# Patterns of a choice for all token tiles in one operation, numbered by GpSimd, and twelve places in the expert loop

### Which function is being tuned?

```
scores = softmax(x @ gate_w.T)                       # 2048 tokens, 64 experts
topk_w, topk_ids = top_k(scores, 6)
topk_w = topk_w / (sum(topk_w) + 1e-20)
routed = sum over the 6 chosen experts e of topk_w[e] *
         ((silu(x @ Wg[e].T) * (x @ Wu[e].T)) @ Wd[e].T)   # inner width 176
shared = (silu(x @ Sg.T) * (x @ Su.T)) @ Sd.T              # inner width 352
y = x0 + routed + shared    # x is x0 normalised over its width
```

### What does the change do?

In route, the six splits of places into tile and cell become one on all 96 columns (`split_slots`). The two patterns of a choice are now each one DVE operation over all 16 token tiles, with the token tile as the innermost dimension: `at_cell` of 128x128x16 and `at_tile` of 128x159x16, as comparisons of two fp16 tensors. The comparison no longer multiplies by the token number; POOL does that in place, one product of 128x128x16 fp16 per choice, and no longer makes any `at_tile`. `turn_back` reads slices of both patterns with a step of 16 elements. DVE's order is new, and `turn_back(k)` waits for POOL's product and DVE's `at_tile`.

In experts, the rows `x`, the shares and the results `y` get L = 12 buffers each; the weights keep R = 6. POOL fetches 11 tiles ahead instead of 5. The sequencers' loops have twelve tile bodies and 11 rounds. The register with the last row's number for `put` is set once before the loop.

```diff
-FLIGHT = 6
+FLIGHT = 12
 # route
-        iota_b = s.sbuf("iota_b", [P, P], F16)
-        token = s.sbuf("token", [P, NTT])
+        iota_b = s.sbuf("iota_b", [P, P, NTT], F16)
+        token = s.sbuf("token", [P, NTT], F16)
...
             for k in range(TOP):
-                if on_pool(k):
-                    pool.wait_ge(split_done, k + 1)
-                    for i in range(NTT):
-                        ins = pool.tensor_scalar(at_tile[:, k, i, :], iota_a[:, :], tile_f[:, k, i:i + 1], None,
-                                                 ALU.is_equal)
-                    ins.then_inc(pool_tiles_set, 1)
+                pool.wait_ge(cells_set, k + 1)
+                pool.tensor_tensor(at_cell[:, k, :, :], at_cell[:, k, :, :],
+                                   token[:, :].unsqueeze(1).to_broadcast([P, P, NTT]), ALU.mult)\
+                    .then_inc(numbers_set, 1)
...
             def turn_back(k):
-                pe.wait_ge(cells_set, k + 1)
-                pe.wait_ge(pool_tiles_set if on_pool(k) else tiles_set,
-                           pool_before(k) + 1 if on_pool(k) else k - pool_before(k) + 1)
+                pe.wait_ge(numbers_set, k + 1)
+                pe.wait_ge(tiles_set, k + 1)
                 for i in range(NTT):
-                    ins = pe.matmul(ps_place(k), at_cell[:, k, i, :], at_tile[:, k, i, :],
+                    ins = pe.matmul(ps_place(k), at_cell[:, k, :, i], at_tile[:, k, :, i],
...
-            def mark_cells(k):
-                for i in range(NTT):
-                    ins = dve.tensor_scalar(at_cell[:, k, i, :], iota_b[:, :], cell_f[:, k, i:i + 1],
-                                            token[:, i:i + 1], ALU.is_equal, ALU.mult)
-                ins.then_inc(cells_set, 1)
-            def mark_tiles(k):
...
+            def mark(k):
+                dve.tensor_tensor(at_cell[:, k, :, :], iota_b[:, :, :],
+                                  cell_f[:, k, :].unsqueeze(1).to_broadcast([P, P, NTT]), ALU.is_equal)\
+                    .then_inc(cells_set, 1)
+                dve.tensor_tensor(at_tile[:, k, :, :], iota_a[:, :, :],
+                                  tile_f[:, k, :].unsqueeze(1).to_broadcast([P, NTILE, NTT]), ALU.is_equal)\
+                    .then_inc(tiles_set, 1)
...
             pick(0)
             mul(2, 1)
-            mark_cells(0)
             pick(1)
+            pick(2)
             mul(2, 2)
-            mark_cells(1)
+            pick(3)
+            pick(4)
             mul(3, 0)
-            pick(2)
-            mark_cells(2)
+            pick(5)
+            split_slots()
+            mark(0)
             mul(3, 1)
-            pick(3)
-            mark_cells(3)
+            mark(1)
+            mark(2)
             mul(3, 2)
-            pick(4)
-            mark_cells(4)
-            mark_tiles(2)
-            pick(5)
-            mark_cells(5)
-            mark_tiles(5)
+            mark(3)
+            mark(4)
+            mark(5)
             for k in range(TOP):
                 fold(k)
 # experts
-    R = FLIGHT
+    R = 6
     G = 3
+    L = FLIGHT
-        x = [s.sbuf(f"x{z}", [P, ROW]) for z in range(R)]
+        x = [s.sbuf(f"x{z}", [P, ROW]) for z in range(L)]
...
-        y = [s.sbuf(f"y{z}", [P, D]) for z in range(R)]
+        y = [s.sbuf(f"y{z}", [P, D]) for z in range(L)]
...
-            for n in range(R - 1):
+            last_row = pool.to_reg(PART_ROWS - 1)
+            for n in range(L - 1):
                 fetch(n)
             for n in range(NTILE):
-                fetch(n + R - 1)
+                fetch(n + L - 1)
                 put(n)
```

More of the change, by code:

```diff
@@ L1596, in experts @@
         cells = [s.sbuf(f"cells{z}", [1, G], I32) for z in range(R // G)]
-        x = [s.sbuf(f"x{z}", [P, ROW]) for z in range(R)]
+        x = [s.sbuf(f"x{z}", [P, ROW]) for z in range(L)]
         picked = s.sbuf("picked", [P, TOP])
-        share = [s.sbuf(f"share{z}", [P, 1]) for z in range(R)]
+        share = [s.sbuf(f"share{z}", [P, 1]) for z in range(L)]
         wgu = [s.sbuf(f"wgu{z}", [P, KD, 2 * FE]) for z in range(R)]
@@ L1624, in experts @@
         y_copied = s.sem("y_copied")
-        y_placed = [s.sem(f"y_placed{z}") for z in range(R)]
+        y_placed = [s.sem(f"y_placed{z}") for z in range(L)]
         shared_out = s.sem("shared_out")
@@ L1633, in __init__ @@
                 self.t, self.c = t, c
-                self.n = t * R + c
+                self.n = t * L + c
                 self.slot, self.bank = c % R, c % G
-                self.turn = t + c // R
+                self.turn = t * (L // R) + c // R
+                self.flight, self.trip = c % L, t + c // L
             def plus(self, d):
@@ L1642, in exists @@
                 return not isinstance(self.n, int) or 0 <= self.n < NTILE
-        TURNS = NTILE // R
+        TURNS = NTILE // L
         def loop(eng, body):
-            for u in range(-2, R):
+            for u in range(-2, L):
                 body(Tile(0, u))
-            with eng.Fori(1, TURNS - 2) as t:
-                for c in range(R):
+            with eng.Fori(1, TURNS - 1) as t:
+                for c in range(L):
                     body(Tile(t, c))
-            for u in range((TURNS - 2) * R, NTILE + 1):
+            for u in range((TURNS - 1) * L, NTILE + 1):
                 body(Tile(0, u))
@@ L1685, in _ @@
             sp.wait_ge(cells_loaded[0], 16)
-            for u in range(R):
-                step(Tile(0, u), True)
+            for u in range(L):
+                step(Tile(0, u), u < R)
             with sp.Fori(1, TURNS - 1) as t:
-                for c in range(R):
+                for c in range(L):
                     step(Tile(t, c), False)
-            for u in range((TURNS - 1) * R, NTILE):
+            for u in range((TURNS - 1) * L, NTILE):
                 step(Tile(0, u), False, u + R - G + 1 < NTILE)
@@ L1699, in turn_x @@
                 wait(pe, xt_ready, u.n)
-                pe.wait_ge(x_loaded[u.slot], 16 * (u.turn + 1))
+                pe.wait_ge(x_loaded[u.flight], 16 * (u.trip + 1))
                 for k in range(KD):
-                    ins = pe.transpose(ps_x[:, k * P:(k + 1) * P], x[u.slot][:, k:D:KD], ident[:, :])
+                    ins = pe.transpose(ps_x[:, k * P:(k + 1) * P], x[u.flight][:, k:D:KD], ident[:, :])
                 ins.then_inc(x_turned, 1)
@@ L1793, in copy_y @@
                 dve.wait_ge(y_done, u.n + 1)
-                if u.plus(-R).exists():
-                    dve.wait_ge(y_placed[u.slot], 16 * u.turn)
-                dve.tensor_scalar(y[u.slot][:, :], ps_y[:, u.bank, 0:D], share[u.slot][:, 0:1], None, ALU.mult)\
+                if u.plus(-L).exists():
+                    dve.wait_ge(y_placed[u.flight], 16 * u.trip)
+                dve.tensor_scalar(y[u.flight][:, :], ps_y[:, u.bank, 0:D], share[u.flight][:, 0:1], None, ALU.mult)\
                     .then_inc(y_copied, 1)
@@ L1802, in take_share @@
                     return
-                dve.wait_ge(x_loaded[u.slot], 16 * (u.turn + 1))
-                dve.scalar_tensor_tensor(out=picked[:, :], in0=x[u.slot][:, ROW_ID:ROW_ID + TOP],
-                                         scalar=owner[:, bass.ds(u.n, 1)], in1=x[u.slot][:, ROW_W:ROW_W + TOP],
-                                         op0=ALU.is_equal, op1=ALU.mult, accum_out=share[u.slot][:, :])\
+                dve.wait_ge(x_loaded[u.flight], 16 * (u.trip + 1))
+                dve.scalar_tensor_tensor(out=picked[:, :], in0=x[u.flight][:, ROW_ID:ROW_ID + TOP],
+                                         scalar=owner[:, bass.ds(u.n, 1)], in1=x[u.flight][:, ROW_W:ROW_W + TOP],
+                                         op0=ALU.is_equal, op1=ALU.mult, accum_out=share[u.flight][:, :])\
                     .then_inc(shared_out, 1)
```

64 lines of the change are left out of this document (28 added, 36 removed).

### Where does the old version spend its time?

How to read it: one execution, slowest core, us unless ns; L and a number is a source line. 1 busy time by engine, 2 the same in 40 slices (tenths; PEclk the granted TensorE clock), 3 DMA queues, 4 the chain that set the end, 5 groups by cost and what they waited for, 6 DMA issues and landing times. The chain is left out here.

```text
span 1584.8 us, 23113 instructions
## 1 busy us (share of the span) xinstructions
PE 1296.5 (82%) x6092; PEld 913.2 (58%) x6092; DVE 782.7 (49%) x2105; ACT 378.4 (24%) x746; POOL 501.6 (32%) x602
## 2 busy tenths in 40 slices
PE   3859999748799999976999679668888888888960
PEld 2435555436588888843555455446666666666640
DVE  6746666277613121153544357954444444444437
ACT  1205555423312111021333221112111111121110
POOL 0042222342200000001000202946666666666640
PEclk9959999888999999988999889879999999999985
DMA  3698887221000000036543202068888788888749
GB/s 110 222 181 115 122 118 113 81 66 63 28 1 1 0 0 1 0 132 205 142 130 101 74 30 59 1 195 261 257 260 243 237 251 255 254 258 248 229 138 337
DMA packets 151178, 218.57 MB, mean 138 GB/s; under 512 B 43974, under 2 KB 80826, under 8 KB 151111
## 3 DMA queue, kind: packets, MB, share of 16 engines
q1 hardware_dynamic: 123175, 170.41, 40.3%
q0 software_dynamic: 15264, 34.78, 7.8%
q10 hardware_dynamic: 12672, 12.58, 2.3%
HBM read 173.11 MB, written 52.50 MB: 142 GB/s over the span
## 5 line engine op out<-in xcount | busy, mean ns | idle before, releaser
L1713 PE MATMUL experts_ps_gu<-experts_wgu,experts_xt 128*128 128x352 f32 x636 | 218.9, 467 | 1.9 <-DMA experts_wgu<-L_ffn_w_gate_up 1.4
L701 DVE TENSOR_REDUCE att_mx<-att_ps 128x1 f32<-128x512 f32 (+3 forms) x240 | 151.7, 654 | 133.2 <-PE att_ps L568 66.5
L1840 POOL DMA_INDIRECT y_parts<-experts_y,moe_target x159 | 161.6, 1016 | 127.1 <-DVE experts_picked L1804 57.0
L564 PE MATMUL att_ps<-att_ks,att_qs 96*128 96x512 f32 (+4 forms) x384 | 157.1, 475 | 30.6 <-DMA att_ks<-k_parts 27.7
L1834 POOL DMA_INDIRECT experts_x<-x_rows,moe_source x159 | 157.2, 989 | 61.4 <-issue 41.9
L1734 PE MATMUL experts_ps_y<-experts_wd,experts_ht 96*128 96x256 f32 x636 | 167.0, 385 | 0.0
L1756 ACT ACTIVATE experts_xt<-experts_ps_x 128x256 f32<-128x256 f32 x159 | 60.9, 383 | 416.4 <-PE experts_ps_x L1702 410.9
L661 ACT ACTIVATE att_pt<-att_ps 128x1024 f32<-128x1024 f32 (+3 forms) x160 | 121.8, 765 | 133.2 <-PE att_ps L586 132.4
L1713 PEld LDWEIGHTS experts_ps_gu<-experts_wgu,experts_xt 128*128 128x128 f32 x636 | 121.6, 193 | 47.2 <-DMA experts_wgu<-L_ffn_w_gate_up 3.1
L564 PEld LDWEIGHTS att_ps<-att_ks,att_qs 96*128 96x128 f32 (+1 forms) x384 | 78.3, 207 | 94.4 <-issue 61.6
L1702 PE MATMUL experts_ps_x<-all_ident,experts_x 128*128 128x128 f32 x318 | 72.2, 309 | 66.7 <-DMA experts_x<-x_rows,moe_source 66.0
(11 more groups left out here) (213 smaller groups left out, 2080.4 us busy)
## 6 DMA issues: line engine op xcount, KB each, us to landing
experts_wgu<-L_ffn_w_gate_up SPq DMA_DIRECT2D x159, 352.0 KB, 4.1
experts_wd<-L_ffn_w_down SPq DMA_DIRECT2D x159, 176.0 KB
att_qs<-q_parts SPq DMA_DIRECT2D x112, 128.0 KB, 3.5
att_ks<-k_parts SPq DMA_DIRECT2D x112, 128.0 KB, 5.3
combine_got<-y_parts ACTq DMA_DIRECT2D x24, 512.0 KB, 8.9
q_parts<-qkv_hi SPq DMA_DIRECT2D x8, 512.0 KB, 2.9
q_parts<-qkv_lo SPq DMA_DIRECT2D x8, 512.0 KB, 3.7
k_parts<-qkv_hi SPq DMA_DIRECT2D x8, 512.0 KB, 2.9
```

The costliest lines, as they stand in the source:

```text
L564: ins = pe.matmul(out, qs[a][z][0:rows_a, h, i * P:(i + 1) * P], ks[a][z][0:rows_a, h, 0:width(i)], start=a == 0, stop=a == last_part and ...
L701: dve.tensor_reduce(mx[:, hs[0]:hs[-1] + 1, i], ps_1[:, (u.c * ng + g) % 2, 0:len(hs) * width(i)] .rearrange("p (h w) -> p h w", h=len(hs) ...
L1713: ins = pe.matmul(ps_gu[:, u.bank, 0:2 * FE], xt[:, u.bank, k, :], wgu[u.slot][:, k, :], start=k == 0, stop=k == KD - 1)
L1840: pool.indirect_dma_start(out=parts_dram[:, :], out_offset=bass.IndirectOffsetOnAxis(ap=target[:, n:n + 1], axis=0), in_=y[n % R][:, :], i ...
```

### How long did it take before?

| | us |
|---|---|
| median of three runs (1586.62 to 1592.08) | 1591.05 |
| profiled execution, its own time | 1586.48 |
| its span from the first to the last instruction | 1584.8 |
| mean granted clock of PE, as a share of full speed | 0.929 |
| busy: PE / DVE / POOL / ACT | 1296.5 / 782.7 / 501.6 / 378.4 |

### What did the forecast say?

It took late gathers to bound the expert loop, and DVE and POOL together route. From the profiled 1586.5 us, 56.7 gained in the loop and 7 lost in route gave 1536.8, put at 1538; range 1513 to 1574.

### What happened to the run time?

New time over old: 0.9716, so faster.

The changed kernel takes 1546.05 us (median of 4 runs, 1545.07 to 1548.76) against 1591.57 for the kernel before beside it: a ratio of 0.9716, 95% interval 0.9682 to 0.975, so 45 us less. The forecast was 1538, its range 1513 to 1574. The profiled execution of after took 1548.76 us with a span of 1547.0.

What follows compares the result with a forecast made beforehand.

Steps and rivals of the forecast that it cites:

- A tile at 2.70: Expert loop: with twelve places a tile falls from 3.06 to 2.70 us, a gain of 56.7 us.
- three limits that don't overlap perfectly: Expert loop: PE at 2.50 us a tile, POOL at 2.61 and DMA at 2.62 to 2.67 together give 2.70.
- The ends at 2.88 and 3.06: Expert loop: DMA gains half of the way (2.88 us a tile, gain 28) or nothing (gain 0).
- The register at nothing: Expert loop: setting put's bounds register once gains nothing, at most 0.1 us a tile where POOL is the bound.
- Comparisons at 1.23 and 1.48: Route on DVE: a mark's two fp16 comparisons take 1.23 + 1.48 us at the fast rate, 5.1 at the slow one.
- DVE and GpSimd exclude each other: Route: comparisons and POOL's product can't run side by side; a choice costs 2.7 + 4.5 = 7.2 us, six 43.2.
- Route's loss of 7: Route: its end comes near 1045.5 against 1038.45 now, so it loses 7 us.
- The sentence on `mul(3, 2)`: Route: queued behind marks, it lets PE's down(3) start near 1014 and end near 1021, well before the last product.
- Half of it: Rival: DMA doesn't reach 0.97, a tile takes 2.88, gain 28; with a slow route 1579 us; chance 0.22.
- already bound: Rival: DMA already bounds the loop, a tile stays at 3.06 and route's loss stands alone: 1600 us; chance 0.08.
- all of it: Rival: POOL's 2.61 is the pace, a gain of 71, and route is even: 1515 us; chance 0.13, it or near it.
- The 1558 for a slow route alone: Within a rival: total time in us if only route's comparisons or products are slow, without slow DMA.

Runs made afterwards that it cites:

- experts_only: The route of before with the experts of after (twelve places, register set once): 1530.3 us, 0.9594 of before.
- small_wd: The route of before and the twelve places, with 16 of wd's 88 rows loaded from the seventh tile on: 1509.6 us, one run.
- register_only: The kernel before with one edit, the last row's number for put set in a register once before the loop: 1567.6 us, 0.983 of before.
- tile_contig: The whole change, but at_tile laid out as [16, 159] instead of [159, 16]: 1533.4 us, one run.
- mul_early: The whole change, but mul(3, 2) moved ahead of mark(1) on DVE: 1537.1 us, one run; route 67.7 us.

### Why was the prediction right, and where it was not?

It was right in direction and size. From profile to profile, 1536.8 was forecast and 1548.76 came. The 12 us are: the loop 427.9 for 426.6 (+1.3), route +13.9 for +7 (+6.9), route's start at 981.47 for 976.42 (+5.0), and the rest -1.2. The start belongs to no step: over the profiles of this study the first pick lies between 975.5 and 982.6, whichever route a kernel has.

- **A tile at 2.70.** Right: 2.71, and 2.70 in `experts_only`. So was the mechanism: the gathers' wait gone, the weights late next, DMA at 0.96 (over 0.93 had been named), and `small_wd` shows that DMA is the bound. The lead too: about 5 and 20 us were worked out, 4.8 and 18.9 came. The reason given for 2.70, three limits that don't overlap perfectly, is not what the runs show. There is one limit: from the fourth tile on after takes 2.67 us a tile, which is the sum's own figure for DMA at 286 GB/s, and the first three at the low clock make it 2.71. That 427.9 fell within 1.3 us of 426.6 is partly luck, as like loops differ by 13 us. The ends at 2.88 and 3.06 had taken the DMA share of 0.83 for a limit; it was that of a loop that waited for its gathers.
- **The register at nothing.** Right for the kernel as changed, wrong as an account of the loop before: alone it is worth 27 us (`register_only`). The step said that the instruction "runs beside the issue before it"; where GpSimd waits for `y` there is no such issue, and the instruction held the wait. With the twelve places both remedies cut the same wait, so their gains don't add.
- **Comparisons at 1.23 and 1.48.** Right to the digit, and with them the choice of the fast rate. `tile_contig` shows the other price, 2.80, where the innermost step is zero.
- **DVE and GpSimd exclude each other.** Right: 1.21 us with no product beside it, 4.5 to 5.1 with one. The product was mis-sized, 3.9 us for 4.5 (5.24 shown, less the 1.3 for which `at_tile` held it), so a choice takes 6.4 us for 7.2, and the products end 38.5 us after the first mark instead of 43.2.
- **Route's loss of 7.** The step that failed is `turn_back`: "the step of 16 elements unpriced by any row: 0 to 4 us more, I take 0". It was 2.6 us more a choice at the low clock, within the bounds named, but the step counted the last choice alone. The sentence on `mul(3, 2)` had PE's `down(3)` ending near 1021 (it was 1024.3) and called that harmless; with six choices at 4.7 us queued behind it, it was not. `mul_early` removes that and leaves route 5.7 us over before. That is close to the 7 of the sum, by two errors that offset each other: there the products end 4.6 us sooner after the first mark than worked out (38.6 for 43.2), and the last `turn_back` takes 2.8 us more (4.9 for half of 4.3).
- **The rivals.** None came. Half of it and already bound rested on 0.83; all of it asked for a route at no cost. The 1558 for a slow route alone does not come out of its terms, which give 1586.5 - 56.7 + 20 = 1550; no step rests on it.

### What carries over to other kernels?

An instruction of 29 ns can still stand between a wait and what everyone waits for: look at which instruction holds the wait, and at the time from its release to the real issue. A layout that makes one engine's operation fast is read by another engine too, so price the operand on both before choosing it. When an edit has two parts in one stage, take them apart singly: here six places with the register, and twelve without, were needed to see that two remedies had cut the same wait.

### What was not expected?

The first three expert tiles take 4.58, 4.13 and 4.68 us in after and 3.76, 2.47 and 2.59 before. Most of that is PE's clock, which sits at its low level (0.50 of 2.4 GHz, so 1.2) from 1062.80 to 1075.80, as it had from 1028 us on, through `turn_back` and 8.9 us of idling; the first `gate_up`s take 2.7 us there and 1.35 afterwards. It looks like the new route's doing, but `register_only`, with the old route, shows 0.50 too and 3.71, 4.10 and 4.99 us; what decides it was not found. The loops of the seven other kernels with twelve places and whole weights lie between 415.4 and 428.6 us with all but the same instructions; that spread of 13 us is not explained either, so differences of a loop below it were not read as effects.
